# A graph layer on one core: unequal parts, with four row blocks a bucket in the last

### Which function is being tuned?

```python
x = x + L0_gnn(layernorm(x), W, bias, src, dst, edge_weight)   # x: 12500 x 256
#   h = xn @ W;  msgs = h[dst] * edge_weight;  agg = segment_sum(msgs, src, 12500);  agg + bias
x = x + L0_ffn(layernorm(x), ...)
#   the 6249 rows with the highest weight go through gelu(x @ w1 + b1) @ w2 + b2, times their weight
```

### Which lines change?

The parts have 28, 28, 27 and 21 steps. The last part's buckets are read with four blocks in place of five, and a fifth for 22 buckets in place of a sixth for 28; so `finish` reads 98 x 4 + 22 blocks, where it read 98 x 5 + 28. While the last part is scattered, the space of the third part is read at five buckets a step (`fast_items`: the second of a step's four groups takes two), in straight code instead of loops. The other parts keep four a step in their first 25 steps. Every bucket of the first two parts must now hold at least 448 rows (416 before), so less of each space is cleared, and one of four clears of the sixth blocks is gone.

```diff
-FLOOR = 416
+FLOOR = 448
+STEPS = (28, 28, 27, 21)
+FIRST_STEP = (0, 28, 56, 83, 104)
+CHUNKS = (5, 5, 5, 4)
+EXTRA_FIRST = (0, 25, 51, 76)
+EXTRA_COUNT = (28, 28, 28, 22)
...
+def closes(k, j):
+
+    return j == STEPS[k] - 1
...
     for k in range(PARTS):
-        last = g.memset(kit.limit[:, k, kit.extra0[k]:kit.extra0[k] + EXTRA], float(STRIDE))
+        if CHUNKS[k] < MAIN:
+            g.memset(kit.limit[:, k, 0:EXTRA_FIRST[k]], float(CHUNKS[k] * P))
+        last = g.memset(kit.limit[:, k, EXTRA_FIRST[k]:EXTRA_FIRST[k] + EXTRA_COUNT[k]], float((CHUNKS[k] + 1) * P))
...
-    kit.extra0 = [round(k * (NT - EXTRA) / (PARTS - 1)) for k in range(PARTS)]
+    kit.extra0 = EXTRA_FIRST
...
+                    for j in range(25, STEPS[0]):
+                        body(0, j, j)
+                elif k == PARTS - 1:
+                    for j in range(1, STEPS[k]):
+                        body(k, j, q0 + j)
...
-                body(k, 25, q0 + 25)
+                    for j in range(25, STEPS[k]):
+                        body(k, j, q0 + j)
...
         def items(k, j, q, bt):
 
             s0 = (k - 1) * ITEMS
             if k == 0 or j == 0:
                 return []
-            i = q - k * PQ - 1
+            if k == PARTS - 1:
+                return fast_items(s0, j, bt)
+            i = q - FIRST_STEP[k] - 1
             if j <= EXTRAS:
                 s = s0 + 5 * i + bt
                 main = ("main", i, bt, s, s - 2 if bt < 2 else s - 1, s - 4)
                 return [main, ("extra", i, 4, s + 1, s - 3, s - 3)] if bt == 3 else [main]
-            if j < 25 or bt < 2:
+            if j < 25 or j == 25 and bt < 2:
                 s = s0 + 5 * EXTRAS + 4 * (i - EXTRAS) + bt
                 late = j == EXTRAS + 1
                 return [("main", i, bt, s, s - 2 if bt < 2 and late else s - 1, s - 4 if late else s - 3)]
             return []
 
+        def fast_items(s0, j, bt):
+
+            def number(m):
+                return s0 + m + min(m // 5, EXTRAS) if m >= 0 else s0 - 1
+
+            def extra_number(e):
+                return s0 + 6 * e + 5 if e >= 0 else s0 - 1
+
+            slots = ((0,), (1, 2), (3,), (4,))
+            todo = []
+            for m in (5 * (j - 1) + r for r in slots[bt]):
+                if m < NT:
+                    todo.append(("main", m // 4, m % 4, number(m), number(m - 2) + 1, number(m - 4) + 1))
+            if bt == 3 and j <= EXTRAS:
+                todo.append(("extra", j - 1, 4, extra_number(j - 1), extra_number(j - 2) + 1, extra_number(j - 2) + 1))
+            return todo
...
         def items_back(k, j, q, bt, back):
 
+            if k == PARTS - 1:
+                n = 4 * j + bt - back
+                return items(k, n // 4, q, n % 4) if n >= 4 else []
             if bt >= back:
                 return items(k, j, q, bt - back)
-            before = {1: 0, 2: 1, EXTRAS + 1: EXTRAS, EXTRAS + 2: EXTRAS + 1, 25: EXTRAS + 2}.get(j, 0)
+            before = {1: 0, 2: 1, EXTRAS + 1: EXTRAS, EXTRAS + 2: EXTRAS + 1, 25: EXTRAS + 2, 26: 25, 27: 26}.get(j, 0)
             return items(k, before, q - 1, bt - back + 4) if j > 0 else []
...
-                        sp.wait_ge(kit.h_stored[b], 16 * (q - 1))
+                        sp.wait_ge(kit.h_stored[b], 16 * (min(q - 1, 25 - b) if isinstance(q, int) else q - 1))
...
-                        sp.wait_ge(scattered[b], 16 * BATCH * k * PQ)
+                        sp.wait_ge(scattered[b], 16 * BATCH * FIRST_STEP[k])
...
-            vec.memset(bad[:, 0:PARTS, NT - 1:NT], 0.0)
-            vec.tensor_scalar(bad[:, 0:PARTS, 0:NT - 1], counts[:, 0:PARTS, 0:NT - 1], float(FLOOR), None, ALU.is_lt)
-            st.wait(vec.tensor_tensor(bad[:, PARTS:, :], counts[:], kit.limit[:], ALU.is_gt))
+            vec.memset(bad[:, 0:2, NT - 1:NT], 0.0)
+            vec.tensor_scalar(bad[:, 0:2, 0:NT - 1], counts[:, 0:2, 0:NT - 1], float(FLOOR), None, ALU.is_lt)
+            st.wait(vec.tensor_tensor(bad[:, 2:, :], counts[:], kit.limit[:], ALU.is_gt))
...
                 if k == 1 and j == 1:
                     clear_space(act, kit, 0, kit.extra0[2], EXTRA, MAIN * P, P)
-                if k == 1 and j == EXTRAS + 1:
-                    clear_space(act, kit, 1, kit.extra0[3], EXTRA, MAIN * P, P)
...
-                    pool.wait_ge(kit.space_cleared[k % 2], 16 * {1: 14, 2: 12, 3: 15}[k])
+                    pool.wait_ge(kit.space_cleared[k % 2], 16 * {1: 14, 2: 12, 3: 14}[k])
...
+    LAST_CHUNKS, PAIRS_LEFT = CHUNKS[-1], EXTRA_COUNT[-1] // 2
...
-        order = list(range(NT, NT + EXTRA // 2)) + list(range(NT))
+        order = list(range(NT, NT + PAIRS_LEFT)) + list(range(NT))
...
-                        sp.dma_start(held(i), at[n * STRIDE:n * STRIDE + MAIN * P, :].rearrange("(p r) d -> p (r d)", r=MAIN)
+                        sp.dma_start(held(i), at[n * STRIDE:n * STRIDE + LAST_CHUNKS * P, :].rearrange("(p r) d -> p (r d)", r=LAST_CHUNKS)
...
-                    for m in range(MAIN if n < NT else 2):
+                    for m in range(LAST_CHUNKS if n < NT else 2):
                         last = t_.matmul(agg_ps[i % RING][:, 0 if n < NT else m, :], lhsT=hot[:, i % RING, m, :], rhs=data[:, m, 0:D],
-                                         start=(m == 0 or n >= NT), stop=(m == MAIN - 1 or n >= NT))
+                                         start=(m == 0 or n >= NT), stop=(m == LAST_CHUNKS - 1 or n >= NT))
...
-                    m = MAIN if n < NT else 2
+                    m = LAST_CHUNKS if n < NT else 2
```

More of the change, by code:

```diff
@@ L151, in build @@
     assert Q <= P and OVER < RUN_EDGES and TAIL == 2 and GROUPS == 24 and SG % 2 == 0 and STAIL == 1
-    assert Q == PARTS * 26 and NT == 98
+    assert Q == FIRST_STEP[PARTS] and NT == 98 and EXTRA_FIRST[-1] + EXTRA_COUNT[-1] == NT
     kit = Kit()
@@ L160, in build @@
     kit.KEPT, kit.SLOTS, kit.SG = KEPT, SLOTS, SG
-    kit.PQ = Q // PARTS
     kit.ROWLEN = D + 1
-    kit.extra0 = [round(k * (NT - EXTRA) / (PARTS - 1)) for k in range(PARTS)]
+    kit.extra0 = EXTRA_FIRST
     kit.xn_dram = nc.dram_tensor("xn_rows", [NT * P, D], F32, kind="Internal").ap()
@@ L167, in build @@
     kit.rel_dram = nc.dram_tensor("rel_rows", [Q, STEP_RUNS, RUN_EDGES], BF16, kind="Internal").ap()
-    SPACE = NT * STRIDE + kit.PQ * STEP_RUNS * RUN_EDGES
+    SPACE = NT * STRIDE + max(STEPS) * STEP_RUNS * RUN_EDGES
     kit.space = [nc.dram_tensor(f"space{i}", [SPACE, kit.ROWLEN], F32, kind="Internal").ap() for i in range(2)]
@@ L488, in _ @@
             for k in range(1, PARTS):
-                last = vec.tensor_scalar(past[:, k - 1:k], col[:], float(k * kit.PQ), float(P), ALU.is_ge, ALU.mult)
+                last = vec.tensor_scalar(past[:, k - 1:k], col[:], float(FIRST_STEP[k]), float(P), ALU.is_ge, ALU.mult)
             st.wait(last)
@@ L544, in spread @@
     space, base, ROWLEN = kit.space, kit.base, kit.ROWLEN
-    N, D, Q, PQ, NT = kit.N, kit.D, kit.Q, kit.PQ, kit.NT
+    N, D, Q, NT = kit.N, kit.D, kit.Q, kit.NT
     GROUPS_A_STEP, RUN_GROUPS = kit.BATCHES, CH // BATCH
@@ L568, in spread @@
         extra_rows = sb(c, "extra_rows", [P, 2 * ROWLEN])
-        bad = hot[0:1, :, :, :].rearrange("o b m e -> o (b m e)")[:, 0:(2 * PARTS + 2) * NT].rearrange("o (a h) -> o a h", h=NT)
+        bad = hot[0:1, :, :, :].rearrange("o b m e -> o (b m e)")[:, 0:(PARTS + 4) * NT].rearrange("o (a h) -> o a h", h=NT)
         rank_bank = [ps(f"rank_ps{i}", [P, 2 * D]) for i in range(2)]
@@ L607, in steps @@
             for k in range(PARTS):
-                q0 = k * PQ
+                q0 = FIRST_STEP[k]
                 body(k, 0, q0)
@@ L682, in load_run @@
                     for b in range(2):
-                        sp.wait_ge(kit.h_stored[b], 16 * (q - 1))
+                        sp.wait_ge(kit.h_stored[b], 16 * (min(q - 1, 25 - b) if isinstance(q, int) else q - 1))
                     hold(kit, sp)
-                if isinstance(q, int) and q == PQ and g == 0:
+                if isinstance(q, int) and q == FIRST_STEP[1] and g == 0:
                     sp.wait_ge(kit.h_stored[0], 16 * (NODES - NODES // 2))
@@ L715, in body @@
                         load_rows(k, *item)
-                    if not (j == 25 and k == PARTS - 1):
+                    if not (closes(k, j) and k == PARTS - 1):
                         if bt % 2 == 1:
-                            load_run(k if j < 25 else k + 1, q + 1, bt // 2)
+                            load_run(k + 1 if closes(k, j) else k, q + 1, bt // 2)
                         else:
@@ L828, in group @@
             def group(k, j, q, bt):
-                last = k == PARTS - 1 and j == 25
+                last = k == PARTS - 1 and closes(k, j)
                 if not (last and bt >= 2):
@@ L936, in body @@
                     message(q, bt)
-                    if not (k == PARTS - 1 and j == 25 and bt == 3):
+                    if not (k == PARTS - 1 and closes(k, j) and bt == 3):
                         ranks(q if bt < 3 else q + 1, (bt + 1) % 4)
```

(20 more changed lines are left out.)

### What does the profiler show before the change?

The page is one execution under the profiler, slowest core; times in us unless marked ns, Lnnn a source line. Parts: engine busy times, 40 slices in busy tenths (PEclk is TensorE's granted clock), DMA queues, the critical chain, the costliest instruction groups (busy, mean ns, idle before and its releaser), DMA issues. The chain is left out here.

```text
span 2859.5 us, 52031 instructions
## 1 busy us (share of the span) xinstructions
PE 2272.0 (79%) x12659; PEld 1831.5 (64%) x12659; DVE 1930.6 (68%) x4335; ACT 1193.1 (42%) x3509; POOL 1889.0 (66%) x1856
## 2 busy tenths in 40 slices
PE   3776677677988788789888868888884999449997
PEld 2555555456867676667676656767663788339996
DVE  3666666656776676677776666767663899866664
ACT  2666666643444344444444444444442122122221
POOL 0777677776777677777777777777776255452443
PEclk8999899979999999999999999999997999659999
DMA  8899998999988997889898979899984999711232
GB/s 240 256 276 280 279 270 250 262 255 291 312 275 292 286 283 232 269 281 291 279 285 265 278 219 295 279 289 281 277 268 151 332 354 355 274 46 30 45 47 37
DMA packets 313487, 705.24 MB, mean 247 GB/s; under 512 B 45435, under 2 KB 158732, under 8 KB 313082
## 3 DMA queue, kind: packets, MB, share of 16 engines
q1 hardware_dynamic: 172682, 400.23, 47.7%
q0 software_dynamic: 89264, 231.89, 24.8%
q10 hardware_dynamic: 51445, 72.02, 8.7%
HBM read 378.97 MB, written 325.00 MB: 246 GB/s over the span
## 5 line engine op out<-in xcount | busy, mean ns | idle before, releaser
L1055 POOL DMA_INDIRECT space<-msg,put_row x1664 | 1602.2, 963 | 589.6 <-issue 419.0
L925 PE MATMUL agg_ps<-held_rows,hot 128*128 128x256 f32 x2940 | 713.1, 389 | 61.5 <-DVE base L782 61.4
L914 PE MATMUL msg_ps<-window_high,pick 128*128 128x256 f32 x1664 | 505.4, 332 | 196.2 <-ACT msg L982 98.5
L982 ACT ACTIVATE msg<-msg_ps,cur 128x256 f32<-128x256 f32 x1664 | 648.3, 476 | 0.0
L925 PEld LDWEIGHTS agg_ps<-held_rows,hot 128*128 128x128 f32 x2940 | 539.8, 192 | 140.4 <-DVE base L782 59.5
L914 PEld LDWEIGHTS msg_ps<-window_high,pick 128*128 128x128 f32 x1664 | 329.3, 198 | 293.7 <-ACT msg L982 210.5
L958 ACT ACTIVATE before_sum<-rank_ps,share_bias,share_scale 128x98 bf16<-128x98 f32 x412 | 178.3, 433 | 738.7 <-PE rank_ps L900 729.9
L915 PE MATMUL msg_ps<-window_low,pick 128*128 128x256 f32 x1664 | 436.6, 291 | 0.0
L825 DVE SCALAR_TENSOR_TENSOR put_row<-edges,rank 128x4 int32<-128x4 f32 x416 | 67.4, 162 | 463.2 <-DMA space<-msg,put_row 448.2
L915 PEld LDWEIGHTS msg_ps<-window_low,pick 128*128 128x128 f32 x1664 | 332.1, 200 | 5.3
L817 DVE TENSOR_TENSOR found<-rank_ps,home 128x392 f32<-128x392 f32 x416 | 233.3, 561 | 141.6 <-ACT before_sum L958 141.4
(11 more groups left out here) (211 smaller groups left out, 2800.3 us busy)
## 6 DMA issues: line engine op xcount, KB each, us to landing
held_rows<-space SPq DMA_DIRECT2D x360, 642.5 KB, 6.3
rel<-rel_rows SPq DMA_DIRECT2D x208, 256.0 KB
window<-h_rows SPq DMA_DIRECT2D x208, 128.0 KB
space<-msg,put_row POOLq DMA_INDIRECT x1664
space<-zero ACTq DMA_DIRECT2D x14, 1799.0 KB
more_rows<-space SPq DMA_DIRECT2D x32, 642.5 KB, 6.3
space<-zero ACTq DMA_DIRECT2D x11, 1574.1 KB, 11.4
out<-base SPq DMA_DIRECT2D x1, 12416.0 KB
```

The source lines that it names most:

```text
L914: t_.matmul(msg_ps[half][:, i, :], lhsT=pick[:, g, e0:e0 + P], rhs=high[:, g, :], start=True, stop=False)
L925: last = t_.matmul(agg_ps[ring % 2][:, 0, :], lhsT=hot[:, ring % 2, m, :], rhs=data[:, m, 0:D], start=(m == 0), stop=(m == MAIN - 1))
L982: last = act.activation(msg[:, bt, kk, 0:D], msg_ps[half][:, i, :], ACT.Copy, scale=cur[:, g, WGT, k0 + kk:k0 + kk + 1])
L1055: pool.indirect_dma_start(out=space[k % 2], out_offset=bass.IndirectOffsetOnAxis(ap=put_row[:, bt, kk:kk + 1], axis=0), in_=msg[:, bt, kk, ...
```

### How long did it take before?

| | |
|---|---|
| time, median of 3 | 2869.19 us |
| profiled execution: time, span | 2861.24 us, 2859.5 us |
| busy: TensorE, VectorE, GpSimd, ScalarE | 79%, 68%, 66%, 42% of the span |
| bytes moved, mean rate | 705.24 MB, 247 GB/s |
| `spread` | about 60 to 2200 us of the span |
| `finish`, its reading of the last space | about 2222 to 2450 us |
| `choose`, `ffn` | from about 2460 us |

### What did the forecast say?

Spread was taken as bound by GpSimd's scatters, finish by full TensorE, with DMA engines and VectorE close. Finish -29, cleared rows -5 and last part +20 sum to -14 us: 2855 us, range 2832 to 2878.

### Did it help?

Run time went up by 3.3%.

The changed kernel takes 2964.61 us (median of 4 runs), the kernel before 2868.99 us in the same comparison: a ratio of 1.0328, 95% interval 1.0306 to 1.0349. It is slower by 3.3%; 2855 us had been forecast.

What follows compares the result with a forecast made beforehand.

Steps and rivals of the forecast that it cites:

- Spread is bounded by GpSimd's scatters: First three parts of spread: GpSimd issues a scatter each 1.25 us, so the new split moves little there.
- fewer cleared rows: Part 0 of spread, where the DMA engines reach 99%: clearing less should give back some 5 us.
- Finish gives 29 us: Finish: a bucket falls from 2.22 to about 1.95 us, 26 us, and three fewer pairs of extra blocks give 3.
- where three limits meet: Last part's 20 five-bucket steps: TensorE 19.6, DMA engines 20.1, GpSimd 20.0 us; taken as 21.2 a step, 20 us lost.
- Strongest way to slower: Last part: five-bucket steps queue behind full DMA engines and TensorE, 22.8 us each, losing 50 us, 2885 us; slower: 0.16.

### Why was the prediction wrong?

The kernel became 3.3% slower, where a gain of 14 us was forecast. The main cause is the order of work in the last part. Two buckets now share one group, and there are two product buffers (`agg_ps`). A buffer comes free by VectorE's sum, which adds the product to `base`, and the sums stayed two groups behind, one group too late for the pair's second product and for the product after it. So TensorE waits twice in every step for a sum, 6.0 us in all, and a step takes 26.8 us. With two sums of a step made earlier it takes 20.9; over 21 steps that is 562.7 - 438.7 = 124 us.

It was shown by moving these two sums in VectorE's order and nothing else: the same work in the same buffers then ran in 2824.7 us (one run) against 2964.6 of the change (2852.6 and 2869.0 for the kernel before in the two comparisons). And it was shown from the other side: the pair with only four buckets a step kept the loss, 26.7 us a step, and four buckets without a pair took 20.9. With these sums moved and some of the 0/1 matrices made later, the change was a gain: 2821.7 us, a ratio of 0.9911 (0.9880 to 0.9943) to the kernel before.

The waits are not the whole of the longer step. From 1850 to 2100 us the step of the change is 27.0 us (148 scatters in 250 us, 16 a step), 6.8 longer than the 20.2 of the run with that order. TensorE's idle time makes 5.1 of it (5.93 us a step for 0.85); the other 1.7 is busy time (21.1 for 19.4), at a granted clock of 0.92 for 0.99. No run separates the clock from the waits.

- *Spread is bounded by GpSimd's scatters, 1.25 us each, so the new split costs the first three parts nothing, and fewer cleared rows give 5 us.* The first half held. By 1790 us GpSimd had done 1378 instructions for 1374 before; one is a new memset, so it is three scatters, about 4 us, ahead. That is the size forecast for the cleared rows, but they are not shown to be its source: at 550 us, in part 0, both kernels had issued 372 scatters, and the four runs of the change spread over 11 us.
- *Finish gives 29 us: its limit passes from TensorE at 2.22 us a bucket to VectorE and the DMA engines at about 1.95.* Right in size, and right that VectorE takes over. From first to last product it took 206.4 us for 234.7, 28.3 less; VectorE is now busy 39.48 of 40 us, at 2.0 us a bucket (90 sums in 180 us). The DMA engines, at 94%, were not full.
- *In the last part TensorE, the DMA engines and GpSimd all come to about 20 us a step; where three limits meet, 21.2 us a step, 20 us lost in all.* This is the step that failed. Its loads were about right: with the two sums moved and some of the 0/1 matrices made later, TensorE was busy 19.4 us a step, where 19.6 was forecast, and the DMA engines 19.2 for 20.1. The price of 1.0 us for their meeting was too high: the step was then 20.2 us from 1850 to 2100 us, with TensorE 96% busy and the DMA engines at 95%, and the last part took no longer than with four buckets. What the step left out was the order. It added up busy time and put the waits between engines at nothing, and the loss lay in these waits and in slower products behind them: TensorE waited 6.0 us a step, while TensorE, VectorE and GpSimd were 58 to 78% busy.
- *Strongest way to slower: the five-bucket steps queue behind full DMA engines and TensorE, 22.8 us a step, 2885 us.* The right stage, with the wrong mechanism, and too small (26.8 us a step, 2964.6 us): the engines were not full, and reading fewer buckets did not help as long as two shared a group.

The diff showed it. Four buckets a step had each sum made one group ahead of the product that takes its buffer over. In the new slots, `((0,), (1, 2), (3,), (4,))`, the second group's second product takes the buffer of the bucket one group back, and the third group's that of the pair's first, likewise one back; but the sums stayed two groups back. Both products then wait for a sum that VectorE reaches only behind the ranks of the same group, and TensorE, which takes its work in order, holds up the next group's messages and ranks meanwhile. The Trainium skill says in "Trainium Kernel Development and Optimization", section "Best Practices", that consistent bubbles can mean that SBUF or PSUM ran out. The trace agrees in part: TensorE has two such gaps in every step (19 in 250 us), over two PSUM buffers. But an earlier release by VectorE was enough here, without a third buffer.

More buffers were not tried. The products of a 256-column bucket fill half of an `agg_ps` of 512 columns, but the Trainium skill, "PSUM — Partial Sum Buffer", section "PSUM bank collisions raise a hardware error", says that two engines in the same bank at the same time raise a hardware error when they meet in the same quadrant of 32 partitions, also at different addresses; no run here shows that.

### What carries over to other kernels?

When a change puts two items where a software pipeline had one, write down for every buffer which earlier item holds it, which engine frees it, and in which slot of that engine's order: a pipeline with two buffers bears a release two slots late only as long as one item comes per slot. Summing busy time tells whether the load fits (here it did, at 20.9 us a step), not whether the order lets it run. If a stage slows while no engine and no DMA is full, look at the waits between two engines that name each other, and try to move the release before adding buffers.

### What did the runs show of the hardware?

Three limits that meet cost less than expected: with five buckets a step, two sums made earlier and some 0/1 matrices later in VectorE's order, at 318 GB/s, a 95% DMA share and TensorE 96% busy, GpSimd still issued a scatter each 1.26 us, where it was 1.27 at 282 GB/s before.

And waits cost TensorE more than their own length. In the change, ten matmul records behind a wait of 3.49 us took 3.53 us; the ten ahead of it took 2.39. The columns of these stretches of the change are busy PE, PEld, DVE, ACT, POOL, clock, DMA share, GB/s:

```profile
2009.48:2011.87 2.39, 2.39 (x13) 1.78 (x10) 0.49 (x2) 2.19 (x8) 1.90 (x2) 1.00 0.86 218
...
2017.00:2018.00 1.00, 1.00 (x4) 0.82 (x3) 0.00 (x0) 0.00 (x0) 0.94 (x1) 0.50 1.00 298
```

The granted clock was 1.00 (2.4 GHz) in the ten ahead of the wait and 0.50 (1.2 GHz) from 2017 to 2018 us, behind it. From 1850 to 2100 us it was 0.92, against 0.99 with VectorE's new order, in which TensorE no longer waits for a sum.
